# Rotary products of a local-attention loop: VectorE's two sine halves and GpSimd's cosine product in another order

## The chip, the cores and the metric

The kernel runs on one core of a Trainium2 chip. The metric is device time in microseconds of one execution, the median of three runs. The engines are TensorE (PE in the profile, its weight loads PEld), VectorE (DVE), ScalarE (ACT), GpSimd (POOL) and SyncE (SP), which issues the DMAs. Each engine works through its own list of instructions in order and waits on semaphores that the others raise.

## What is computed

Input is one sequence of 2048 tokens with 128 features, in float32. First comes causal attention with rotary positions over all tokens, a residual and a layer norm. Then come two layers (DEPTH = 2) of local attention and a gated feed-forward part, and a last residual and norm. The change touches only the two layers, and there the attention. The reference, cut to that part:

```python
def _layer(x, wqkv, qs, ksc, wo, lg, lb, w1, b1, w2, b2):
    h = shift_token(x)
    q, k, v = jnp.split(h @ wqkv, 3, axis=-1)
    q = l2norm(q) * qs
    k = l2norm(k) * ksc
    q, k = rotary_xpos(q, k)
    o = local_attention(q, k, v)
    x = x + o @ wo
    ...
def rotary_xpos(q, k):
    ...
    q = q * cos * scale + rotate_half(q) * sin * scale
    k = k * cos / scale + rotate_half(k) * sin / scale
    return (q, k)
```

There are 8 heads of 64 features, and the attention looks at a window of 64 tokens and the one before it. Queries and keys are each the sum of a cosine product and a sine product whose halves are swapped.

## The kernel before

The 2048 tokens are 16 tiles (TILES) of 128. In each layer the program first runs a **projection phase** over the 16 tiles, then an **attention loop** of steps t = -1 to 17, then the feed-forward part. T = 16 l + t numbers tiles through both layers, and u = t % 2 picks one of two buffers.

In the projection phase GpSimd stages the input of tile t+2 as a high and a low part (lines 417, 419), TensorE multiplies it by the weights (lines 639 to 641), ScalarE squares and saves (lines 869 to 883), and VectorE sums squares, inverts norms and saves the keys (lines 1154, 1160, 1166, 1148). All normalised rows lie in `qk_all`, with the heads of the queries first and those of the keys behind.

The rotary products are made ahead of the attention step that needs them:

- `times_sin` on VectorE, line 1182: two instructions per tile, h = 0 and h = 1, each 128 x 512. Each reads two tensors of SBUF (`qk_all`, `scaled`) and writes a half of every head into `ts` (whose one buffer lies in `big`, so that a row may name either). Each raises `s_ts` by one.
- `front` on GpSimd, line 430: one instruction per tile of 128 x 1024, also from two tensors of SBUF, into `tc`, which lies in `big`. It raises `s_tc` by one. Tiles 0 and 1 are made in the projection phase. For t >= 2 it first waits for `s_ts` to reach 2T+1, so for the first sine half of the same tile.
- `transposes` on TensorE, lines 658 and 659: transposes `tc` and `ts` of one side (keys, s = 1, or queries, s = 0) into one bank, so that their sum stands there. It waits for both sine halves and for `s_tc` to reach T+1.

The sum of both then goes through ScalarE (lines 890, 895) to `scores` on TensorE (line 681). VectorE adds the mask and takes the maximum of each head (`maximum`, eight instructions of line 1205), ScalarE takes exponentials (line 904), VectorE inverts their sums (`invert_sums`, line 1211), GpSimd multiplies by the inverse (line 453, 128 x 1024, called the normalisation below), TensorE transposes the probabilities (`transpose_probs`, line 692, in two halves), and `values` multiplies by the values (line 704). VectorE copies that out (`save_out`, line 1217), TensorE projects (`project_out`, line 713), and VectorE adds the residual (`residual`, line 1223, two instructions, each with one input in PSUM and one in SBUF).

In step t the lists are written by hand. VectorE: maximum(t), times_sin(t+2, half 0), save_out(t-2), residual(t-2), times_sin(t+2, half 1), invert_sums(t). GpSimd: front(t+2), normalisation(t). TensorE: scores(t), keys of t+1, values(t-2), queries of t+1, transpose_probs(t-1, first half), project_out(t-2), transpose_probs(t-1, second half). SyncE reloads the table `scaled` for the second layer when all products of the first have been made.

## Time and profile before

| what | us |
| --- | --- |
| median of 3 runs | 525.23 (524.93 to 525.99) |
| the profiled execution, whole | 526.67 |
| span from its first to its last instruction | 524.9 |
| busy: PE, ACT, DVE, POOL | 455.8, 356.9, 349.6, 263.9 |
| line 430, cosine products (32) | 77.0 |
| line 1182, sine halves (64) | 24.7 + 22.8 |
| line 453, normalisations (32) | 60.7 |

The profiled execution took 526.67 us, 1.44 us above the median of the runs, and 1.8 us of it lie outside its span. A row of the timeline gives the start, the duration, the engine, the line and what is written from what. In square brackets stands the idle time of the engine before it and who ended it. Durations on one engine overlap: a VectorE instruction of 0.69 us is followed by the next after 0.60 to 0.61. The granted clock of TensorE has a mean of 0.956 over the span.

### The profile page before, as it was taken

To read this page: it belongs to the slowest core of one execution; us is meant where nothing else is said; L and a number is where in the kernel's file an instruction comes from. 1 tells how busy PE (TensorE), PEld (TensorE's weight loads), DVE (VectorE), ACT (ScalarE), POOL (GpSimd) and SP (SyncE) were. 2 spreads that over 40 slices of the span, in tenths; PEclk is the share of its full clock that TensorE was granted. 3 is DMA by queue.
4 is the path that set the end of the run, shared out by engine and by line. 5 is a ranking of instruction groups with operands and counts; after the bars stand their busy time and mean duration, and the time that the engine had idled before them with its cause. 6 is when DMAs were issued, how large, how long until landed. Compare 5 with 4: busy or idle time off the path is not lost.

```text
span 524.9 us, 12235 instructions
## 1 busy us (share of the span) xinstructions
PE 455.8 (87%) x4284; PEld 365.9 (70%) x4284; DVE 349.6 (67%) x1117; ACT 356.9 (68%) x1001; POOL 263.9 (50%) x247
## 2 busy tenths in 40 slices
PE   6877889997997599999987998995799999987973
PEld 3555778886776588888864776774688888855652
DVE  2567544457899777777755464998677777645563
ACT  1433443342897888788886874996888887868664
POOL 6552340001235476666642465881866666550990
PEclk9889999998999999999999797999999999997996
DMA  8433400000232422222265000334122322210002
GB/s 248 142 87 60 83 0 1 1 2 0 81 127 97 148 84 83 81 84 82 82 155 88 0 2 20 121 121 125 39 87 87 83 82 83 84 41 0 0 2 81
DMA packets 42185, 37.71 MB, mean 72 GB/s; under 512 B 21986, under 2 KB 28428, under 8 KB 42124
## 3 DMA queue, kind: packets, MB, share of 16 engines
q1 hardware_dynamic: 42124, 36.92, 24.2%
q8 instruction: 35, 0.57, 0.5%
q14 instruction: 26, 0.21, 0.1%
HBM read 27.47 MB, written 9.44 MB: 70 GB/s over the span
## 4 chain that ended last, share of the span: by engine, by line
PE 38%; DVE 28%; ACT 13%; issue 6%; POOL 4%; DMA 1%; DVEq 0%; POOLq 0%; ACTq 0%
DVE big L1205 7%; PE ps L681 6%; PE ps L713 5%; PE ps L551 4%; PE ps L692 3%; DVE ss L1160 3%; DVE nmax L1045 3%; DVE ot L1217 2%; DVE ss L1154 2%; PE ps L571 2%; PE ps L769 2%; PE ps L564 2%; DVE big L1182 2%; DVE qk_all L1148 2%; PE ps L771 2%
## 5 line engine op out<-in xcount | busy, mean ns | idle before, releaser
L904 ACT ACTIVATE big<-big,smax 128x128 f32<-128x128 f32 x256 | 99.3, 390 | 19.8 <-DVE smax L1205 19.8
L430 POOL TENSOR_TENSOR big<-qk_all,scaled 128x1024 f32<-128x1024 f32 x32 | 77.0, 2406 | 52.7 <-DVE big L1182 34.8
L453 POOL TENSOR_TENSOR big<-big,sinv 128x1024 f32<-128x1024 f32 x32 | 60.7, 1897 | 37.5 <-DVE sinv L1211 37.5
L1205 DVE CUSTOM_DVE_ANT_0 big<-ps,mask,qinv 128x128 f32<-128x128 f32 x240 | 67.6, 347 | 4.0 <-PE ps L681 0.9
L658 PE MATMUL ps<-ident,big 128*128 128x128 f32 x256 | 62.1, 284 | 8.7 <-DVE big L1182 2.5
L904 ACT ACTIVATION_READ_ACCUMULATOR big<-big,smax 128x1 f32 x256 | 48.2, 188 | 0.0
L658 PEld LDWEIGHTS ps<-ident,big 128*128 128x128 f32 x256 | 36.0, 140 | 17.2 <-issue 10.7
L846 ACT ACTIVATE big<-ps,bias 128x129 f32<-128x129 f32 (+15 forms) x16 | 18.7, 1170 | 35.0 <-DVE bias L1048 35.0
L571 PE MATMUL ps<-qk_all,big 128*128 128x128 f32 x272 | 38.0, 285 | 5.1 <-DVE big L231 2.7
L417 POOL CAST hs_hi<-x 128x128 fp32r<-128x128 f32 x16 | 4.6, 290 | 75.1 <-DVE x L1088 55.0
L692 PE MATMUL ps<-ident,big 128*128 128x128 f32 x256 | 38.9, 274 | 3.4 <-POOL big L453 1.8
L681 PE MATMUL ps<-kring,qt 64*64 64x128 f32 x1024 | 35.3, 275 | 6.8 <-ACT qt L895 6.8
L910 ACT ACTIVATE big<-ps 128x512 f32<-128x512 f32 x64 | 37.7, 589 | 4.3 <-PE ps L692 4.1
L571 PEld LDWEIGHTS ps<-qk_all,big 128*128 128x128 f32 x272 | 33.8, 195 | 9.7 <-DVE big L231 4.2
L639 PE MATMUL ps<-wqkv_hi,hs_hi 128*128 128x512 f32 x96 | 40.4, 420 | 0.1
L713 PE MATMUL ps<-ot,wo 128*128 128x128 f32 x256 | 35.6, 282 | 4.8 <-DVE ot L1217 4.7
L713 PEld LDWEIGHTS ps<-ot,wo 128*128 128x128 f32 x256 | 31.3, 191 | 11.9 <-issue 11.8
L640 PE MATMUL ps<-wqkv_lo,hs_hi 128*128 128x512 f32 x96 | 39.4, 410 | 0.0
L641 PE MATMUL ps<-wqkv_hi,hs_lo 128*128 128x512 f32 x96 | 39.2, 408 | 0.0
L1045 DVE TENSOR_REDUCE nmax<-ps 128x1 f32<-128x129 f32 (+15 forms) x16 | 20.6, 1289 | 23.8 <-PE ps L554 20.0
L681 PEld LDWEIGHTS ps<-kring,qt 64*64 64x64 f32 x1024 | 27.7, 132 | 12.3 <-issue 9.0
L472 POOL TENSOR_TENSOR gu_lo<-big,gu_hi 128x512 fp32r<-128x512 f32 (+1 forms) x24 | 30.3, 1290 | 8.3 <-ACT gu_hi L962 8.2
(165 smaller groups left out, 1255.1 us busy)
## 6 DMA issues: line engine op xcount, KB each, us to landing
v_dram<-v_tmp SPq DMA_DIRECT2D x32, 256.0 KB, 2.0
vs<-v_dram SPq DMA_DIRECT2D x32, 256.0 KB, 2.8
vm<-v_dram SPq DMA_DIRECT2D x62, 128.0 KB, 3.1
scaled<-in_xpos SPq DMA_DIRECT2D x8, 512.0 KB, 6.6
qk_all<-in_rope SPq DMA_DIRECT2D x4, 512.0 KB, 8.9
wqkv<-in_w_qkv SPq DMA_DIRECT2D x2, 768.0 KB, 4.4
big<-in_x SPq DMA_DIRECT2D x4, 256.0 KB, 8.3
out<-qk_all SPq DMA_DIRECT2D x4, 256.0 KB, 2.3
```

What stands on the lines that cost most here:

```text
L430: g.tensor_tensor(tc[u].rearrange("p (s h) d -> p s h d", s=2), qk_all[:, t].rearrange("p (s h) d -> p s h d", s=2), scaled[:, 0, :, t:t + ...
L453: g.tensor_tensor(pr.rearrange("p (b k) -> p b k", b=8), sc[u].rearrange("p (b k) -> p b k", b=8), sinv[:, :, None].to_broadcast([P, 8, P] ...
L571: ins = mm(ps[:, 6 + i % 2, 0:P], ptb[:, lot % 2, P * a:P * (a + 1)], v1[:, k, :], start=k == 0, stop=k == i)
L639: mm(ps[:, 3 * u + a, :], hs_hi[:, u, :], wqkv_hi[:, part], start=True, stop=False)
L640: mm(ps[:, 3 * u + a, :], hs_hi[:, u, :], wqkv_lo[:, part], start=False, stop=False)
L641: mm(ps[:, 3 * u + a, :], hs_lo[:, u, :], wqkv_hi[:, part], start=False, stop=True).then_inc(s_proj, 1)
L658: mm(ps[:, bank, P * g:P * (g + 1)], cos[:, c:c + P], ident[:], is_transpose=True, start=True, stop=False)
L681: ins = mm(ps[w0:w1, score_bank(u, b), P * g:P * (g + 1)], qt[h0:h1, g, w], keys[h0:h1, g], start=True, stop=True, skip_group_check=True)
L692: ins = tr(ps[:, 4, P * a:P * (a + 1)], pr[:, c:c + P], ident[:])
L713: ins = mm(ps[:, 0, 0:P], wo[:, l, g, :], ot[:, g, :], start=g == 0, stop=g == PAIRS - 1)
L904: act_fn(sc[u][:, P * c:P * (c + 1)], sc[u][:, P * c:P * (c + 1)], ACT.Exp, scale=-1.0, bias=smax[:, u, c:c + 1], accum_out=ssum[:, c:c + ...
L1205: v.tensor_tensor_reduce(sc[u][:, P * c:P * (c + 1)], s, (mask2_first if t == 0 else mask2)[:].rearrange("p a k -> p (a k)"), scale=qinv[: ...
```

## The change

VectorE's order in a step changes, GpSimd's cosine product becomes two instructions with the keys first, its wait is for both sine halves and begins with tile 3, and each side's transposes wait for their own cosine half alone.

```diff
@@ block.sync
-                    sp.wait_ge(s_tc, TILES * (l + 1))
+                    sp.wait_ge(s_tc, 2 * TILES * (l + 1))
@@ block.gpsimd, front
-                    if t >= 2:
-                        pool.wait_ge(s_ts, 2 * T + 1)
+                    if t >= 3:
+                        pool.wait_ge(s_ts, 2 * T + 2)
                     pool.wait_ge(s_qs, T + 1)
                     pool.wait_ge(s_ks, T + 1)
                     after(pool, s_tt, 2 * (T - 1))
-                    g.tensor_tensor(tc[u].rearrange("p (s h) d -> p s h d", s=2), qk_all[:, t].rearrange("p (s h) d -> p s h d", s=2),
-                                    scaled[:, 0, :, t:t + 1, :].to_broadcast([P, 2, HEADS, DH]),
-                                    ALU.mult).then_inc(s_tc, 1)
+                    for s in (1, 0):
+                        heads = slice(HEADS * s, HEADS * (s + 1))
+                        g.tensor_tensor(tc[u][:, heads, :], qk_all[:, t, heads, :],
+                                        scaled[:, 0, s, t:t + 1, :].to_broadcast([P, HEADS, DH]),
+                                        ALU.mult).then_inc(s_tc, 1)
@@ block.tensor, transposes
                     pe.wait_ge(s_ts, 2 * T + 2)
-                    pe.wait_ge(s_tc, T + 1)
+                    pe.wait_ge(s_tc, 2 * T + (1 if s else 2))
@@ block.vector, step
+                    if t + 2 < TILES:
+                        times_sin(t + 2, T + 2, u, 1)
                     if t >= 2:
                         residual(t - 2, T - 2)
-                    if t + 2 < TILES:
-                        times_sin(t + 2, T + 2, u, 1)
                     if t < TILES:
                         invert_sums(t, T, u)
```

VectorE in a step of the attention loop, from the last maximum of a tile to the inverse of the sums, before. Line 1182 is a sine half, 1217 the copy out, 1223 the residual, 1211 the inverse.

```order
L1205 ISA smax 128x1
L1182 TENSOR_TENSOR big<-qk_all,scaled 128x16x32
L1217 COPY ot<-ps 128x512
L1223 TENSOR_TENSOR xb<-ps,x 64x128 x2
L1182 TENSOR_TENSOR big<-qk_all,scaled 128x16x32
L1211 RECIPROCAL sinv<-ssum 128x8
```

The same place after the change (lines stand two further down):

```order
L1207 ISA smax 128x1
L1184 TENSOR_TENSOR big<-qk_all,scaled 128x16x32
L1219 COPY ot<-ps 128x512
L1184 TENSOR_TENSOR big<-qk_all,scaled 128x16x32
L1225 TENSOR_TENSOR xb<-ps,x 64x128 x2
L1213 RECIPROCAL sinv<-ssum 128x8
```

The second sine half now stands ahead of the two residual instructions, directly behind the copy out.

GpSimd from the staging of the last tile of the projection phase into the attention loop, before, with the semaphores that each waits for: the cosine products of tiles 1 and 2, the normalisation of tile 0, the product of tile 3, the normalisation of tile 1.

```order
L419 TENSOR_TENSOR hs_lo<-x,hs_hi 128x128 [waits hs_high_staged]
L430 TENSOR_TENSOR big<-qk_all,scaled 128x1024 [waits k_saved,q_saved,tables_scaled]
L430 TENSOR_TENSOR big<-qk_all,scaled 128x1024 [waits k_saved,q_saved,qk_transposed,times_sin,tables_scaled]
L453 TENSOR_TENSOR big<-big,sinv 128x1024 [waits exp_inv]
L430 TENSOR_TENSOR big<-qk_all,scaled 128x1024 [waits k_saved,q_saved,qk_transposed,times_sin,tables_scaled]
L453 TENSOR_TENSOR big<-big,sinv 128x1024 [waits probs_transposed,exp_inv]
```

The same stretch after the change:

```order
L419 TENSOR_TENSOR hs_lo<-x,hs_hi 128x128 [waits hs_high_staged]
L432 TENSOR_TENSOR big<-qk_all,scaled 128x512 [waits k_saved,q_saved,tables_scaled]
L432 TENSOR_TENSOR big<-qk_all,scaled 128x512
L432 TENSOR_TENSOR big<-qk_all,scaled 128x512 [waits k_saved,qk_transposed,q_saved,tables_scaled]
L432 TENSOR_TENSOR big<-qk_all,scaled 128x512
L455 TENSOR_TENSOR big<-big,sinv 128x1024 [waits exp_inv]
L432 TENSOR_TENSOR big<-qk_all,scaled 128x512 [waits k_saved,q_saved,qk_transposed,times_sin,tables_scaled]
L432 TENSOR_TENSOR big<-qk_all,scaled 128x512
L455 TENSOR_TENSOR big<-big,sinv 128x1024 [waits probs_transposed,exp_inv]
```

Each product is two rows, of which the second waits for nothing, and the product of tile 2 no longer waits for `times_sin`.

## Rows read from the trace of the kernel before

**Rows 1.** Chain of waits, one step of layer 0: start, us, what.
```profile
250.61 0.61 DVE big L1182
251.21 0.61 DVE ot L1217
251.96 1.13 PE ps L713 x8
...
253.53 1.10 PE ps L681 x32
```

**Rows 2.** Timeline, DVE, the same step: start, us, what, [idle before].
```profile
250.52 0.69 DVE L1182 TENSOR_TENSOR big<-qk_all,scaled 128x512 f32<-128x512 f32 x1
251.13 0.68 DVE L1217 COPY ot<-ps 128x512 f32<-128x512 f32 x1
253.12 0.61 DVE L1223 TENSOR_TENSOR xb<-ps,x 64x128 f32<-64x128 f32 x2 [1.31 <-PE ps L713]
253.77 0.69 DVE L1182 TENSOR_TENSOR big<-qk_all,scaled 128x512 f32<-128x512 f32 x1
...
254.70 0.35 DVE L1205 CUSTOM_DVE_ANT_0 big<-ps,mask,qinv 128x128 f32<-128x128 f32 x1
...
256.88 0.69 DVE L1182 TENSOR_TENSOR ts<-qk_all,scaled 128x512 f32<-128x512 f32 x1
```

**Rows 3.** Timeline, POOL, the same step.
```profile
251.35 2.36 POOL L430 TENSOR_TENSOR big<-qk_all,scaled 128x1024 f32<-128x1024 f32 x1 [1.15 <-DVE big L1182]
254.65 1.90 POOL L453 TENSOR_TENSOR big<-big,sinv 128x1024 f32<-128x1024 f32 x1 [0.95 <-DVE sinv L1211]
```

**Rows 4.** Timeline, PE, the same step and the next.
```profile
251.96 1.13 PE L713 MATMUL ps<-ot,wo 128*128 128x128 f32 x8 [0.17 <-DVE ot L1217]
...
254.51 0.33 PE L658 MATMUL ps<-ident,big 128*128 128x128 f32 x1
...
257.55 0.60 PE L692 MATMUL ps<-ident,big 128*128 128x128 f32 x4
```

**Rows 5.** Timeline, DVE, head of the attention in layer 0, then in layer 1.
```profile
163.43 2.10 DVE L1182 TENSOR_TENSOR big<-qk_all,scaled 128x512 f32<-128x512 f32 x1
...
170.92 0.68 DVE L1182 TENSOR_TENSOR ts<-qk_all,scaled 128x512 f32<-128x512 f32 x1
...
173.62 0.35 DVE L1205 CUSTOM_DVE_ANT_0 big<-ps,mask_first,qinv 128x128 f32<-128x128 f32 x1 [1.18 <-PE ps L681]
...
175.80 1.29 DVE L1182 TENSOR_TENSOR big<-qk_all,scaled 128x512 f32<-128x512 f32 x2
178.20 0.20 DVE L1211 RECIPROCAL sinv<-ssum 128x8 f32<-128x8 f32 x1 [1.11 <-ACT big L904]
...
180.45 1.86 DVE L1182 TENSOR_TENSOR ts<-qk_all,scaled 128x512 f32<-128x512 f32 x2
...
354.63 2.11 DVE L1182 TENSOR_TENSOR big<-qk_all,scaled 128x512 f32<-128x512 f32 x1
```

**Rows 6.** Timeline, POOL, head of the attention in layer 0.
```profile
162.57 2.41 POOL L430 TENSOR_TENSOR big<-qk_all,scaled 128x1024 f32<-128x1024 f32 x1
176.62 2.69 POOL L430 TENSOR_TENSOR big<-qk_all,scaled 128x1024 f32<-128x1024 f32 x1 [11.64 <-DVE big L1182]
179.27 1.90 POOL L453 TENSOR_TENSOR big<-big,sinv 128x1024 f32<-128x1024 f32 x1
```

**Rows 7.** Timeline, PE, head of the attention in layer 0.
```profile
170.19 0.27 PE L659 MATMUL ps<-ident,big 128*128 128x128 f32 x1
...
179.45 0.30 PE L658 MATMUL ps<-ident,big 128*128 128x128 f32 x1 [1.58 <-POOL big L430]
```

**Rows 8.** Timeline, POOL, a pair of 128x512 products in the first attention.
```profile
14.51 1.27 POOL L377 TENSOR_TENSOR gu_hi<-v_tmp,qt_hi 128x512 fp32r<-128x512 f32 x1 [2.44 <-ACT qt_hi L826]
15.74 1.27 POOL L377 TENSOR_TENSOR gu_lo<-v_tmp,hn_hi 128x512 fp32r<-128x512 f32 x1
```

**Rows 9.** Page, costliest groups: out<-in xcount | busy, mean ns | idle before, releaser.
```profile
L472 POOL TENSOR_TENSOR gu_lo<-big,gu_hi 128x512 fp32r<-128x512 f32 (+1 forms) x24 | 30.3, 1290 | 8.3 <-ACT gu_hi L962 8.2
```

## The prediction, made before the changed kernel was run

> **What bounds the kernel now.** I read the chain of waits first, then the timelines of the engines in one step of the attention loop, then the two heads of that loop, since only there do the moved instructions stand. In the loop the chain goes round once per step: a sine half, the copy out, project_out, the second half of the probability transposes, the scores [rows 1], and from there through eight maxima to the next sine half. VectorE's first maximum stands at 254.70 us and the next first sine half at 256.88, so 2.18 us later; the first sine halves of two steps stand at 250.52 and 256.88, which is a period of **6.36 us** [rows 2]. The reader is to see that the second sine half (253.77) is not on this ring: it sits behind the residual, which waited 1.31 us for TensorE [rows 2]. Nor is GpSimd: it ends its product at 253.71 and its normalisation at 256.55 [rows 3]. TensorE is idle for only 0.17 us ahead of project_out [rows 4], so it is a second ring just below the first.
>
> The one coupling that matters is between VectorE's sine halves and GpSimd. At 162.57 GpSimd starts the product of tile 1 and is busy until 164.98 [rows 6]; VectorE's sine half of 163.43 takes 2.10 us, not 0.69, and ends at 165.53 [rows 5], 0.55 after GpSimd. Layer 1 has the same (2.11) [rows 5]. The other way round, the product of 176.62, begun while two sine halves ran until 177.09, takes 2.69 us, not 2.36 [rows 3, 5, 6]. The copy, the residual and the maxima, which have at most one input in SBUF, keep their length beside GpSimd [rows 2, 3]. So a sine half and a GpSimd instruction that reads SBUF exclude one another, for whole instructions. A blocked sine half ends 0.55 after GpSimd, a free one 0.69 after its start: it loses nothing if GpSimd ends at most 0.14 after its start.
>
> **Part 1: the steady step.** The second sine half moves ahead of the residual. It now starts at 251.13 + 0.61 = 251.74, one spacing behind the copy, and ends at 252.43, inside the 1.31 us in which VectorE waited for project_out [rows 2]. Its cost is nothing; the cover left is 0.6 us, and were it gone the residual, which frees nothing on the ring, would slip. The residual stays at 253.12, where TensorE releases it. The inverse, now right behind the residual, moves up a little, but this gives nothing: GpSimd is not free then (below), and the maxima wait for the scores of 253.53 anyway [rows 1, 2]. The keys' transposes (254.51) come 0.98 us behind the scores' start [rows 1, 4] and then as before, since the sine half that ended at 254.46 was just in time: worth 0 to 0.1 us to TensorE, which only makes its 0.17 us of idle time longer.
>
> GpSimd pays. Its product started 0.83 us after the start of the first sine half (250.52 to 251.35) [rows 2, 3]; it now starts 0.83 after the second, at 252.57. The pair is not shown by this trace; the nearest row is a pair of 128x512 products whose second starts 1.23 behind the first and takes 1.27, so **2.50 us** against 2.36 [rows 3, 8]. Its lower end is 2.36, for it handles the same elements. Its upper end is 1.29 + 0.14 + 1.29 = 2.72, from the slower group of that size [rows 9] and the 0.14 us that a product starts after the sine half that released it [rows 2, 3]. I take 2.50. The keys' half is ready at 253.8, 0.7 ahead of their transposes (254.51) [rows 4]. A normalisation that finds its inputs ready starts 0.04 before the product's end (179.27 against 179.31) [rows 6], so now at 252.57 + 2.46 = 255.03 instead of 254.65, and ends at 256.93 with its 1.90 [rows 3]. TensorE wants it at 257.55 [rows 4]: 0.6 to spare. But VectorE's next sine half wants SBUF at 256.88, and loses nothing up to 256.88 + 0.14 = 257.02. Spare: **0.09 us**. As a ring: sine to second sine 1.22, to the product 0.83, pair 2.46, normalisation 1.90, less 0.14, is 6.27 us against 6.36. So the steady step, of which 12 in each layer carry a product with this wait (tiles 4 to 15), costs 0, by a hair.
>
> **Part 2: the sine half of tile 0.** The product of tile 1 is now two instructions. The first ends at 162.57 + 1.27 = 163.84 [rows 6, 8]. If VectorE, waiting since 163.43, goes in between, it ends at 163.84 + 0.55 = 164.39 instead of 165.53 [rows 5]: 1.14 us earlier, on an engine whose next instructions are on the chain. The second half of the product waits, ends at about 165.5, and nobody needs it before the keys of tile 1. **Gain 1.14 per layer.** If GpSimd goes on at once, the sine half ends at 162.57 + 2.50 + 0.55 = 165.62, a loss of 0.09.
>
> The Trainium skill ("SBUF — State Buffer", section Who interferes with whom) states that a two-input VectorE instruction and a GpSimd one that reads SBUF block each other fully and that whoever issues first has the ports for the whole instruction. That agrees with [rows 5, 6]; read for the gap between two halves it speaks for VectorE, which issued at 163.43, ahead of the second half's 163.80, while no row here shows such a gap. By it this part is worth the 1.14, and by the other reading it costs 0.09.
>
> **Part 3: the product of tile 2.** Without the wait for the sine half it starts once tile 0 is transposed (170.19 + 0.27 = 170.46) [rows 7], at about 170.53 instead of 176.62 [rows 6], in the earlier clock of before. That is 0.4 ahead of the sine half of tile 1 at 170.92 [rows 5], which ends at 170.53 + 1.27 + 0.55 = 172.35 (before 171.60); the second product half then runs to 173.48 and blocks the other sine half until 174.03. VectorE's next small operation ends at about 174.15, so the first maximum moves from 173.62, where it had waited 1.18 for the scores [rows 5], to 174.20: **a loss of 0.58**. In return the keys of tile 2, which stood at 179.45 after 1.58 us of waiting for GpSimd [rows 7], come right behind the scores, at 178.4. The normalisation of tile 0, held up to 179.27 by that product [rows 6], starts right behind the first inverse, which goes from 178.20 to 178.78 and takes 0.20 [rows 5], so at 179.05: 0.2 ahead, of which ScalarE, later with its own exponentials, passes on about 0.1 (an estimate). The sine halves of tile 3 (180.45, 1.86 for two) [rows 5] run free, the product of tile 3 follows at 182.5, the normalisation of tile 1 at 185.0 to 186.9, and this blocks the sine half of tile 4 by 0.2. At the first project_out I come out 0.07 later than before. So the shifts nearly cancel: +0.07 per layer, 0 to 0.4 by how the small gaps fall. With GpSimd holding both halves the first maximum comes at 174.5 and the same count gives +0.37.
>
> **The rest.** The product of tile 0 lengthens GpSimd's list by 0.14 in the projection phase, where VectorE sets the pace: 0. SyncE's wait counts to double and ends before the table is loaded: 0.
>
> **Sum.** Two layers of -1.14 + 0.07 are -2.1 us. The profiled execution of 526.67 would become 524.6; the median of 525.23 becomes **523.1**.
>
> **The rivals.** (a) GpSimd keeps the ports between its halves. Then each layer has +0.09 and +0.37, in all +0.9: 526.1. For it: the second half is queued with nothing to wait for. Against: VectorE's request is older, and the product of 176.62 let the sine half under way finish first [rows 5, 6]. (b) GpSimd's ring takes over in the steady step, which ends **slower**. It decides at a pair above 2.50 + 0.09 = 2.59 us. At the upper end of 2.72 each of 24 steps loses 0.13, which is 3.1, and the heads lose some 0.2 more per layer: 525.23 - 2.1 + 3.1 + 0.4 = 526.6, and up to 527.5 if the 0.14 of tolerance is half used. For it: a margin of 0.09 rests on sums of six durations. Against: the durations repeat within 0.01. (c) The product of tile 2 does not get in the way of tile 1's sine halves, because its start slips behind them. Then the 0.58 is saved and the normalisation of tile 0 comes 0.8 earlier: about -0.6 more per layer, 521.9. (d) The 1.14 is real but gone by the first project_out, since ScalarE or TensorE comes last at the head: about 525.
>
> **How the numbers follow.** Forecast -2.1 (523.1, its own range 522.4 to 524.1): 0.58. (a) 0.15, (b) 0.10, (c) 0.07, (d) 0.10. The range of 522.0 to 526.3 takes in (a), (c) in part and (d), and leaves out most of (b) and the rest of (c), under 0.2. A measurement here tells 0.2%, 1.05 us, from no change: faster is below 524.2, slower above 526.3. Forecast and (c) give faster, less a little for their edge: 0.61; (b) and a third of (a) give slower: 0.14; the rest, (d) and most of (a), is same: 0.25.
>
> **What would show it.** In the timeline of the changed kernel the first sine half of tile 0 at 163.4 and 354.6 less its shift takes about 0.96 us: part 2 right; 2.2: (a). The first maximum of tile 0 against its scores shows the 0.58. In the steady step the period stays at 6.36, the pair shows 2.50, and the first sine half stays at 0.69; were it longer, the step's period grows and (b) holds. The keys of tile 2 no longer wait for GpSimd. I am wrong if the sine half of tile 0 stays at 2.1, or if the period moves by over 0.05.

## The result, and the profile after

The changed kernel takes 521.0 us in the median of 20 runs (518.9 to 524.9), against 525.3 (524.1 to 527.3) for the kernel before on the same chip: ratio **0.9923**, 95% interval 0.9905 to 0.9940. The forecast was 523.1, in a range of 522.0 to 526.3, so the sign was right and the size was off: -4.3 us in the medians (-4.0 by the ratio) where -2.1 was counted. Three more comparisons, told below with the experiments, gave 0.995, 0.9939 and 0.9925.

Every line number of the changed kernel is 2 higher than in the rows ahead of the prediction. VectorE in the head of layer 0, against [rows 5]:

```profile
160.93 0.98 DVE L1184 TENSOR_TENSOR big<-qk_all,scaled 128x512 f32<-128x512 f32 x1
...
167.31 1.53 DVE L1184 TENSOR_TENSOR ts<-qk_all,scaled 128x512 f32<-128x512 f32 x1
168.76 0.24 DVE L1168 RECIPROCAL rn<-rn 128x16 f32<-128x16 f32 x1
168.93 1.60 DVE L1184 TENSOR_TENSOR ts<-qk_all,scaled 128x512 f32<-128x512 f32 x1
170.44 0.21 DVE L1198 TENSOR_SCALAR qinv<-rn 128x128 f32<-128x128 f32 x1
170.69 0.35 DVE L1207 CUSTOM_DVE_ANT_0 big<-ps,mask_first,qinv 128x128 f32<-128x128 f32 x1
```

GpSimd at the same place, against [rows 6]:

```profile
160.08 2.99 POOL L432 TENSOR_TENSOR big<-qk_all,scaled 128x512 f32<-128x512 f32 x2
167.03 2.95 POOL L432 TENSOR_TENSOR big<-qk_all,scaled 128x512 f32<-128x512 f32 x2 [3.96 <-PE ps L661]
176.41 1.90 POOL L455 TENSOR_TENSOR big<-big,sinv 128x1024 f32<-128x1024 f32 x1 [6.43 <-DVE sinv L1213]
```

Three things are to be seen. The sine half of tile 0 lasts 0.98 us instead of 2.10, and the pair that it interrupts is stretched from 2.50 to 2.99: VectorE did get in between the two halves. Tile 2's product starts at 167.03, 0.28 ahead of tile 1's first sine half, and that half and the next now last 1.53 and 1.60 us (0.68 and 0.63 before). And the first maximum follows right behind them, with no wait on TensorE: it stands 3.38 us behind the first of these halves (170.69 - 167.31), where it stood 2.70 behind (173.62 - 170.92).

The keys of tile 2 on TensorE no longer wait for GpSimd, against the 1.58 us of [rows 7]:

```profile
174.70 1.10 PE L683 MATMUL ps<-kring,qt 64*64 64x128 f32 x32 [0.78 <-ACT qt L897]
175.74 0.33 PE L660 MATMUL ps<-ident,big 128*128 128x128 f32 x1
```

The steady step on VectorE, against [rows 2]:

```profile
247.77 0.69 DVE L1184 TENSOR_TENSOR big<-qk_all,scaled 128x512 f32<-128x512 f32 x1
248.37 0.68 DVE L1219 COPY ot<-ps 128x512 f32<-128x512 f32 x1
248.97 0.68 DVE L1184 TENSOR_TENSOR big<-qk_all,scaled 128x512 f32<-128x512 f32 x1
250.37 0.61 DVE L1225 TENSOR_TENSOR xb<-ps,x 64x128 f32<-64x128 f32 x2 [0.72 <-PE ps L715]
251.27 0.20 DVE L1213 RECIPROCAL sinv<-ssum 128x8 f32<-128x8 f32 x1 [0.29 <-ACT big L906]
...
254.12 0.68 DVE L1184 TENSOR_TENSOR ts<-qk_all,scaled 128x512 f32<-128x512 f32 x1
```

and on GpSimd, against [rows 3] and [rows 8]:

```profile
249.78 2.50 POOL L432 TENSOR_TENSOR big<-qk_all,scaled 128x512 f32<-128x512 f32 x2 [1.98 <-issue]
252.25 1.89 POOL L455 TENSOR_TENSOR big<-big,sinv 128x1024 f32<-128x1024 f32 x1
```

The second sine half fills 0.6 of the 1.31 us ahead of the residual. The pair takes 2.50 us, as its row in the first attention had it, and the normalisation ends at 254.14, just as the next sine half starts (254.12, undisturbed at 0.68). The period is 254.12 - 247.77 = 6.35 us. The chain of waits in the step has the members of [rows 1]:

```profile
247.85 0.60 DVE big L1184
248.46 0.61 DVE ot L1219
249.07 0.14 issue
249.20 1.13 PE ps L715 x8
250.33 0.44 PE ps L694 x4
250.77 1.10 PE ps L683 x32
```

**Where the time went.** The starts of a few VectorE instructions (milestones of its timeline) cut an execution into stretches; "attention" reaches from the first sine half of tile 0 to the first operation of the feed-forward part (line 1260 before, 1262 after). In us, for two profiled executions of each kernel ("again" is e5_before_again and e5_after_again, told below):

| stretch | before | before, again | after | after, again |
| --- | --- | --- | --- | --- |
| launch to end of the first attention's statistics | 124.35 | 123.31 | 122.76 | 122.71 |
| layer 0, first sum of squares to first sine half | 31.09 | 30.16 | 30.18 | 31.21 |
| layer 0, tile 0's first sine half to its second | 4.16 | 4.17 | 3.04 | 3.05 |
| layer 0, tile 1's first sine half to first maximum | 2.70 | 2.69 | 3.38 | 3.38 |
| layer 0, first maximum to first copy out | 13.63 | 13.63 | 13.93 | 13.08 |
| layer 0, 12 steady steps | 75.98 | 76.01 | 75.85 | 75.86 |
| layer 0, attention in all | 122.20 | 122.23 | 121.91 | 121.07 |
| layer 0, feed-forward to layer 1's first sum | 37.45 | 36.79 | 36.90 | 36.45 |
| layer 1, attention in all | 121.97 | 123.49 | 121.41 | 122.52 |
| layer 1, feed-forward to the end | 48.30 | 48.08 | 47.79 | 48.05 |
| span | 524.9 | 521.9 | 519.2 | 520.6 |

In layer 0 the kernel before has 122.2 us each time, and the changed one 121.07 where TensorE had its full clock all through. That is -1.13: -1.12 (sine half of tile 0), +0.68 (tile 1's), -0.55 (what follows up to the first copy out), -0.12 (twelve steady steps), and small change. Layer 1 is at full clock in the first execution before (121.97) and in no profiled execution of the changed kernel, so its entries in the table mix the schedule with the clock. Much of the rest of the 5.7 us between the first and the third column lies where the change moves nothing: 1.59 of it before the two layers have even begun. These stretches also differ between two executions of one kernel.

What differs there is TensorE's granted clock. The view by windows shows it (columns: window, its length, busy time and count of PE, PEld, DVE, ACT and POOL, granted clock, DMA share, GB/s). The kernel before, for the time up to the first sum of squares of layer 0, the feed-forward part of layer 0, and the end:

```profile
0.00:132.34 132.34, 109.81 (x658) 87.74 (x659) 72.72 (x173) 48.08 (x85) 40.35 (x64) 0.95 0.24 62
285.63:323.08 37.45, 32.89 (x118) 24.15 (x119) 19.73 (x29) 23.95 (x37) 20.33 (x19) 0.84 0.00 1
476.60:524.90 48.30, 33.92 (x128) 24.86 (x128) 25.66 (x70) 29.93 (x53) 25.43 (x21) 0.80 0.07 22
```

The changed kernel in its best profiled execution (e10_after_fourth, span 517.7), with the head of layer 0 as its second row:

```profile
0.00:130.19 130.19, 107.55 (x658) 85.60 (x659) 74.42 (x173) 48.20 (x85) 40.41 (x64) 0.97 0.24 63
161.34:184.20 22.86, 16.11 (x214) 13.43 (x213) 19.68 (x71) 17.74 (x60) 11.36 (x8) 1.00 0.34 111
282.43:318.80 36.37, 30.52 (x119) 22.09 (x120) 19.74 (x29) 23.95 (x37) 20.35 (x19) 0.95 0.00 1
470.13:517.70 47.57, 31.95 (x128) 23.66 (x128) 25.64 (x70) 30.04 (x53) 25.41 (x21) 0.85 0.07 23
```

The same matmuls of the feed-forward part (118 or 119 records) are busy 32.89 us at a mean clock of 0.84 and 30.52 us at 0.95. The stretch lasts 37.45 or 36.37 us.

### The profile page after: what moved, and what is told of

Same layout as the page of the kernel before. It is cut to its first block, busy times and chain, and to the rows that moved or that the text cites. A ratio compares the mean times of both kernels' runs of the same rounds, so it can differ in the third digit from the quotient of the medians.

```text
span 519.2 us, 12267 instructions
## 1 busy us (share of the span) xinstructions
PE 453.6 (87%) x4284; PEld 364.5 (70%) x4284; DVE 349.4 (67%) x1117; ACT 356.3 (69%) x1001; POOL 268.4 (52%) x279
## 4 chain that ended last, share of the span: by engine, by line
PE 41%; DVE 28%; ACT 10%; issue 6%; POOL 4%; DVEq 1%; POOLq 0%; ACTq 0%
DVE big L1207 7%; PE ps L715 6%; PE ps L683 6%; PE ps L553 4%; PE ps L694 3%; DVE ot L1219 3%; DVE nmax L1047 3%; PE ps L573 2%; ACT big L906 2%; PE ps L771 2%; DVE ss L1162 2%; PE ps L566 2%; DVE ts L1184 2%; DVE ss L1156 2%; PE ps L772 2%
## 5 line engine op out<-in xcount | busy, mean ns | idle before, releaser
L432 POOL TENSOR_TENSOR big<-qk_all,scaled 128x512 f32<-128x512 f32 x64 | 82.3, 1307 | 58.8 <-issue 47.8
L660 PE MATMUL ps<-ident,big 128*128 128x128 f32 x256 | 64.7, 292 | 3.9 <-DVE ts L1184 1.5
L660 PEld LDWEIGHTS ps<-ident,big 128*128 128x128 f32 x256 | 37.1, 145 | 11.8 <-issue 8.1
L694 PE MATMUL ps<-ident,big 128*128 128x128 f32 x256 | 38.8, 274 | 4.9 <-POOL big L455 3.1
L573 PE MATMUL ps<-qk_all,big 128*128 128x128 f32 x272 | 37.3, 281 | 5.1 <-DVE big L231 2.7
L642 PE MATMUL ps<-wqkv_lo,hs_hi 128*128 128x512 f32 x96 | 38.1, 397 | 0.0
L694 PEld LDWEIGHTS ps<-ident,big 128*128 128x128 f32 x256 | 29.5, 141 | 7.9 <-POOL big L455 5.5
```

Source lines behind the costliest of these rows:

```text
L432: g.tensor_tensor(tc[u][:, heads, :], qk_all[:, t, heads, :], scaled[:, 0, s, t:t + 1, :].to_broadcast([P, HEADS, DH]), ALU.mult).then_inc ...
L573: ins = mm(ps[:, 6 + i % 2, 0:P], ptb[:, lot % 2, P * a:P * (a + 1)], v1[:, k, :], start=k == 0, stop=k == i)
L642: mm(ps[:, 3 * u + a, :], hs_hi[:, u, :], wqkv_lo[:, part], start=False, stop=False)
L660: mm(ps[:, bank, P * g:P * (g + 1)], cos[:, c:c + P], ident[:], is_transpose=True, start=True, stop=False)
L694: ins = tr(ps[:, 4, P * a:P * (a + 1)], pr[:, c:c + P], ident[:])
```

## The experiments

**Two halves of the story, each alone.** e1 keeps the kernel before and only halves the products of tiles 0 and 1, those that stand ahead of the loop:

```diff
-                    g.tensor_tensor(tc[u] ..., ALU.mult).then_inc(s_tc, 1)
+                    if t < 2:
+                        for s in (1, 0):
+                            ... # 128x512, as in the change
+                                            ALU.mult).then_inc(s_tc, 1)
+                    else:
+                        g.tensor_tensor(tc[u] ..., ALU.mult).then_inc(s_tc, 2)
-                    pe.wait_ge(s_tc, T + 1)
+                    pe.wait_ge(s_tc, 2 * T + (1 if s else 2))
```

> The kernel before with one part of the change alone: the cosine products of tiles 0 and 1 in two instructions, keys first. All other products stay whole and wait as before. Theory P (ports): the sine half of tile 0 gets in between the halves in both layers (0.97 us long instead of 2.10), so 2 x 1.13 = 2.3 us faster at the same granted clock, ratio about 0.9957. Theory C (clock): whatever else is measured, in this run and in the changed kernel, goes with the mean granted clock; the changed kernel's 4.0 us are about 2.2 of schedule and the rest of clock, so this run lies at -2.3 with 0.956 of clock and at up to -4 with 0.967. Theory S (schedule alone): the 4.0 us come from all parts together, this part gives 2.3 and the clock's mean does not matter.

Measured: 523.5 us, ratio 0.9961 [0.9936, 0.9987], as Theory P had it. The sine half of tile 0 lasts 1.00 us in both layers, tile 1's two stay at 0.68 and 0.63. From tile 0's first sine half to its second it is 3.06 us instead of 4.16.

e2 is the converse, the whole change but with whole products for tiles 0 and 1 (`if t >= 2:` around the two halves, otherwise one operation that raises `s_tc` by 2):

> The changed kernel, with the cosine products of tiles 0 and 1 again as one instruction each. Theory P: loses the 2.3 us, so the sine half of tile 0 takes 2.1 us again and the kernel is at about 523.3 if the rest of the change keeps what it gives (-1.8), ratio 0.9965. If the rest gives nothing by schedule, and the clock is as before, the ratio is 1.000. Theory S: 0.9965 at any clock.

Measured: 524.7 us, ratio 1.0004 [0.9974, 1.0033]. Its sine half of tile 0 is back at 2.09, and tile 1's are at 1.53 and 1.60 in layer 0. In layer 1 tile 2's product came 1.02 us behind tile 1's first sine half, which lasts 0.68. So the counted gain hangs on part 2, and parts 1 and 3 together come to zero within 1.7 us, which is what this comparison can tell.

**Tile 2's product and its wait.** e3 and e4 put a wait back, for the sines of tile 2 or for those of tile 1:

```diff
-                    if t >= 3:
-                        pool.wait_ge(s_ts, 2 * T + 2)
+                    if t >= 2:
+                        pool.wait_ge(s_ts, 2 * T + 2)                      # e3
+                        pool.wait_ge(s_ts, 2 * T + (2 if t >= 3 else 0))   # e4, in its place
```

> The changed kernel, with the wait for both sine halves put back for the cosine product of tile 2. The sine halves of tile 1 run free (two of 0.6 instead of 1.5 us), and the first maximum is released by the scores again. By the rows, the product of tile 2 starts at about +1.5 us behind the first maximum's end, its first half 1.25 later, and the normalisation of tile 0 comes 0.5 later than in the kernel before. Theory P with my count of part 3 (zero net): 0.3 to 0.5 us slower per layer than the changed kernel at the same clock. Theory C: the stretch at half clock that the changed kernel shows in the transposes of tile 1 (170.6 to 173.9) may be gone, which gives 0.8 per layer back, so no slower or even faster.

> The changed kernel, with the cosine product of tile 2 waiting for the sine halves of tile 1 alone, so that it blocks neither of them and still ends before the first inverse. Theory P: the 0.58 us by which the first maximum was late are saved, and the normalisation of tile 0 follows the first inverse at once: 0.6 to 0.9 us faster per layer than the changed kernel, so 1.2 to 1.8 in all, about 519.5. Theory C: in addition the stretch at half clock in the head may be gone; the difference is read at equal clock. If the head is held by another engine, it is level with the changed kernel.

Measured: e3 522.2, ratio 0.9954 [0.9931, 0.9977]; e4 521.4, ratio 0.9924 [0.9900, 0.9949]. In both, the sine halves of tile 1 are back at 0.68 and 0.63. The first maximum in layer 0 hardly gained from that here (3.33 and 3.31 us behind the half, against 3.38): in both executions TensorE ran tile 0's last work at half its clock just then (169.3 to 172.7 us). Here is e4:

```profile
168.96 1.73 PE L683 MATMUL ps<-kring,qt 64*64 64x128 f32 x32 [1.91 <-ACT qt L897]
170.62 0.47 PE L660 MATMUL ps<-ident,big 128*128 128x128 f32 x1
170.89 0.42 PE L661 MATMUL ps<-ident,ts 128*128 128x128 f32 x1
```

against 1.10 for the same 32 matmuls in the row of the changed kernel above. So this execution does not price the wait. The same kernel follows twice more below.

**Is the result itself firm?** The changed kernel and the kernel before, each against the kernel before:

> The changed kernel once more, beside the kernel before. Theory C: 521 to 521.5 us at a mean clock of about 0.965; at equal clock it is only 0.6 us (0 to 1.2) ahead of the kernel before. Theory S: about -4 us at any clock, so -4 also where the two clocks agree.

> The kernel before once more, on the chip and in the same rounds as the three that follow, so that its granted clock can be set against theirs. Theory C (clock): its mean granted clock is about 0.953, a good hundredth below the changed kernel's 0.965, and a hundredth goes with about 2.6 us, as within the runs of one kernel. Theory S (schedule): the clocks of the two kernels have the same mean, and 0.965 against 0.953 was chance of the chip or of the hour. Ratio 1.000 by both.

Measured: changed 523.4, ratio 0.9950 [0.9933, 0.9968]; before against itself 1.0005 [0.9981, 1.0029]. The gain is there, and is here 2.6 us rather than 4.0. The mean granted clock of the runs was 0.964 against 0.953. Neither theory has this: C expected 521 to 521.5 us at that clock, S a gain of 4 at any clock. In this profiled execution the sine half of tile 0 in layer 1 shows how narrow the gap is that it must meet. VectorE and GpSimd:

```profile
350.03 1.78 DVE L1184 TENSOR_TENSOR big<-qk_all,scaled 128x512 f32<-128x512 f32 x1
```

```profile
348.71 2.54 POOL L432 TENSOR_TENSOR big<-qk_all,scaled 128x512 f32<-128x512 f32 x2
```

In the first profiled execution the two stood like this:

```profile
350.00 0.69 DVE L1184 TENSOR_TENSOR big<-qk_all,scaled 128x512 f32<-128x512 f32 x1
```

```profile
348.79 3.05 POOL L432 TENSOR_TENSOR big<-qk_all,scaled 128x512 f32<-128x512 f32 x2
```

A sine half that starts 1.21 us behind the pair (350.00 - 348.79) runs free and pushes the second product half back. One that starts 1.32 us behind it lasts 1.78, since the second product half, seen by itself, had started 0.06 us earlier:

```profile
349.97 1.28 POOL L432 TENSOR_TENSOR big<-qk_all,scaled 128x512 f32<-128x512 f32 x1
```

In the six profiled executions of the changed kernel there are twelve such heads. In nine the sine half was waiting ahead of the gap and lasts 0.97 to 1.00; the others, all in layer 1, have 0.69, 1.57 and 1.78. In these three VectorE was late already: it waited for ScalarE ahead of the sum of squares before the sine half, as here in e5_after_again:

```profile
347.88 0.69 DVE L1156 TENSOR_REDUCE ss<-big 128x8 f32<-128x512 f32 x1 [0.38 <-ACT big L871]
```

So the length of the sine half alone does not tell what was saved. From the sum of squares two before it to the one behind it the four executions of the kernel before take 6.31 or 6.32 us. The nine heads take 5.20, the one with 0.69 takes 5.25, and those with 1.78 and 1.57 take 6.46 and 6.43: there the gain of 1.12 is gone. Why ScalarE was late is not shown. It also happened in e8_loop_only, whose product is whole.

**The order alone, with one product.** e6 is the kernel before with the new order on VectorE and one product that waits for both sine halves:

```diff
-                        pool.wait_ge(s_ts, 2 * T + 1)
+                        pool.wait_ge(s_ts, 2 * T + (2 if t >= 3 else 1))
-                    if t >= 2:
-                        residual(t - 2, T - 2)
                     if t + 2 < TILES:
                         times_sin(t + 2, T + 2, u, 1)
+                    if t >= 2:
+                        residual(t - 2, T - 2)
```

> The kernel before with one part of the change alone: VectorE's second sine half ahead of the residual sums, and the cosine product, still one instruction, waiting for both halves from tile 3 on (for tile 2 as before). By the rows the product now starts at 252.57 instead of 251.35 and takes 2.36, so it ends at 254.93, 0.4 us behind the keys' transposes of 254.51. The steady step then goes round as scores, product, keys: theory P expects the keys' transposes 0.4 to 0.6 later, TensorE's 0.17 us of idle time used up, and the period 0.2 to 0.4 us longer, 2.5 to 10 us slower in all. If the period stays at 6.36, the halves in the loop were not needed, and the result is 0 at equal clock.

Measured: 528.8, ratio 1.0063 [1.0035, 1.0091]. The twelve steady steps take 77.56 us in layer 0 and 77.47 in layer 1 (75.98 and 75.68 before). Every second step or so is 6.55 us instead of 6.36. (Its profiled execution is the slow end of its runs, with 532.05 us, since TensorE passed the head of layer 1 at its low clock; the steady steps are not touched by that.) In the groups by line, the transposes of line 658 stand idle 16.9 us in e6,

```profile
L658 PE MATMUL ps<-ident,big 128*128 128x128 f32 x256 | 64.9, 292 | 16.9 <-issue 9.6 <-DVE big L1182 2.6 <-DVE qk_all L1148 2.4
```

8.7 us in the kernel before,

```profile
L658 PE MATMUL ps<-ident,big 128*128 128x128 f32 x256 | 62.1, 284 | 8.7 <-DVE big L1182 2.5 <-DVE qk_all L1148 2.5 <-POOL big L430 1.9
```

and 3.9 us in the changed kernel:

```profile
L660 PE MATMUL ps<-ident,big 128*128 128x128 f32 x256 | 64.7, 292 | 3.9 <-DVE ts L1184 1.5 <-DVE big L1184 1.3 <-DVE qk_all L1150 1.2
```

In e6's timelines the likely reason is seen in one step: the product ends at 243.92, and the keys' transposes start at 244.02, behind 0.26 us of idle time for which the profile names no releaser. The two rows are GpSimd's and TensorE's:

```profile
241.55 2.37 POOL L430 TENSOR_TENSOR big<-qk_all,scaled 128x1024 f32<-128x1024 f32 x1 [2.13 <-issue]
```

```profile
244.02 0.30 PE L658 MATMUL ps<-ident,big 128*128 128x128 f32 x1 [0.26 <-issue]
```

So the order alone costs the loop some 3.4 us over both layers, and the split takes this cost away. That it does so by the keys' half, ready 1.1 us sooner (2.37 - 1.27), is read from these rows; two halves with the queries first were not run. The prediction had that half ready 0.7 ahead of need, and the steady step at zero.

**Can the clock be bought?** e7 is the kernel before with extra TensorE work whose result nobody reads (products of the identity with itself, up to 16 in a row) at places where it idled: among the transposes of tiles 4, 8 and 12 that end the first stage, twice at the end of the attention loop of each layer, and ahead of the last group of the feed-forward part of layer 0:

```diff
+            def extra(n, bank):
+                for _ in range(n):
+                    mm(ps[:, bank, 0:P], ident[:], ident[:], start=True, stop=True)
```

> The kernel before, with additional 128x128 products of the identity by itself on TensorE, written to a free bank, in three places where it waits and which come ahead of stretches at half clock: between the transposes of x0, around the variances at the start of the feed-forward part, and ahead of the last gated product of the first layer. Nothing reads them. Theory C: the stretches at half clock at 127 to 134, 287 to 294 and 318 to 325 us become shorter or go, the mean clock rises by 0.005 to 0.02 and the time falls by 1 to 4 us though work was added. Theory S: time as before or up to 1 us more, since the additional products fill waits only.

Measured: 525.5, ratio 1.0025 [0.9990, 1.0059]. The mean granted clock rose to 0.968, more than in the changed kernel, and the time did not fall by the 1 to 4 us that Theory C expected. The view by windows shows low stretches in the heads of both layers, which the kernel before passes at 1.00 in its first profiled execution:

```profile
165.00:175.00 10.00, 7.75 (x64) 6.84 (x64) 7.81 (x28) 6.55 (x19) 0.16 (x1) 0.66 0.63 194
356.00:366.00 10.00, 7.76 (x64) 6.84 (x64) 7.76 (x29) 6.49 (x18) 0.00 (x0) 0.66 0.49 144
```

The one in layer 0 is new: all four executions of the kernel before pass that head at full clock. The one in layer 1 is not, for the kernel before has it too in its later executions. This is e9_before_look_1:

```profile
356.00:366.00 10.00, 7.61 (x64) 6.70 (x64) 7.82 (x28) 6.44 (x18) 0.00 (x0) 0.66 0.47 143
```

Against the mean of these four, e7's execution reaches the layers 1.5 us sooner and is 1.0 us shorter in the two projection phases, but 0.9 longer in the attention of layer 0 and 1.2 longer in the feed-forward part of layer 0 (38.28), where work was added. So a higher mean clock is by itself no gain; it matters where the stretches at 1.2 GHz fall.

**The change in its two places.** The head alone (tiles 0 to 2 as in the change, the rest as before) and the loop alone (from tile 3 on as in the change), beside the whole, all on one chip:

```diff
+                    if t < 3:      # head only; "t >= 3" in loop only
+                        for s in (1, 0):
+                            ... # two halves, each raises s_tc by 1
+                    else:
+                        g.tensor_tensor(tc[u] ..., ALU.mult).then_inc(s_tc, 2)
```

> The change for tiles 0 to 2 alone: their cosine products in two halves and tile 2's without its wait; from tile 3 on one operation, the old wait and the old order. Theory 1 (the schedule): everything that the change gains stands in the head, -1.1 us per layer, so -2.2 us, ratio 0.996, and as much as the whole change at an equal granted clock. Theory 2 (TensorE's clock through the steady steps): the head gives -2.2 and the mean granted clock stays at before's 0.953 to 0.957, so this kernel stays behind the whole change by 0.5 to 2 us. Theory 3 (the clock through the head, where TensorE waits 1.58 us less for the keys of tile 2 and reaches the loop in another state): this kernel shows the whole change's mean clock, 0.964, and its whole gain, ratio 0.992 to 0.995.

> The change from tile 3 on alone: tiles 0 and 1 whole, tile 2 whole with its old wait, the rest as in the change. Theory 1 (the schedule): ratio 1.000 within 0.002, a steady step of 6.35 us as before. Theory 2 (TensorE's clock through the steady steps): the mean granted clock rises from 0.953 to about 0.964, and the time falls by 0.5 to 2 us though no stretch at full clock is shorter, ratio 0.996 to 0.999. Theory 3 (the clock through the head): mean clock 0.953, ratio 1.000.

> The whole change once more, beside its two parts on one chip. Theory 1: ratio 0.9945 to 0.996, which is the sum of the two parts. Theories 2 and 3: ratio 0.992 to 0.995 with a mean granted clock about 0.011 above before's, the extra over theory 1 being the clock's.

Measured: head 523.9, ratio 0.9969 [0.9946, 0.9992], mean clock of its runs 0.961; loop 525.2, ratio 0.9991 [0.9971, 1.0010], clock 0.954; whole 522.9, ratio 0.9939 [0.9916, 0.9962], clock 0.964; the kernel before 525.6, clock 0.953. The head alone gives 1.6 of the whole change's 3.2 us here, and two thirds of the rise of the clock. Theory 1's 0.996 and 1.000 lie in the two intervals. Theory 2 is out, since the loop alone leaves the clock where it was. Theory 3 has the direction right and less than its size. The whole is not told apart from its parts taken together (0.9969 times 0.9991, so 0.9960).

> The whole change with one wait: tile 2's product waits for the sines of tile 1, as in e4_wait_for_tile1, here beside the whole change in the same rounds. By the stretches at full clock this saves the blocked sine halves of tile 1 (1.53 and 1.60 us against 0.68 and 0.63), so it should be 0.3 us per layer faster than the whole change, ratio to it 0.999. If the two were equal, the head's loss of part 3 is hidden behind something else.

Measured: 521.0, ratio 0.9905 [0.9872, 0.9939]. Here TensorE had its full clock in both heads, and the first maximum waits for the scores again, as before the change:

```profile
167.28 0.68 DVE L1184 TENSOR_TENSOR ts<-qk_all,scaled 128x512 f32<-128x512 f32 x1
167.88 0.24 DVE L1168 RECIPROCAL rn<-rn 128x16 f32<-128x16 f32 x1
168.04 0.63 DVE L1184 TENSOR_TENSOR ts<-qk_all,scaled 128x512 f32<-128x512 f32 x1
...
169.97 0.35 DVE L1207 CUSTOM_DVE_ANT_0 big<-ps,mask_first,qinv 128x128 f32<-128x128 f32 x1 [1.18 <-PE ps L683]
```

It stands 2.69 us behind the half, and the first copy out follows 13.08 us behind it, as in the changed kernel at full clock: the 0.68 is saved whole, where 0.3 per layer was expected. The attention takes 120.40 us in layer 0 and 120.36 in layer 1, against 122.20 and 121.97 before (both at full clock), so 3.4 us less in all.

**Do the other stretches differ for good?** Two more profiled executions of each kernel, on one chip:

> The kernel before, for another sample of its stretches. Theory 1 (the granted clock falls in other places in each execution, and the change only happens to be profiled at good ones): the stretches that the change leaves alone (up to the end of the first stage, the projection, the feed-forward layer) scatter by 1 to 2 us and overlap those of the changed kernel. Theory 2 (the change shifts the clock for good): from the first sine half to the attention's end of each layer before is longer by 1.1 us at full clock, and the projection and feed-forward stretches of before are longer by 0.3 to 1 us each in nearly every execution.

> The whole change, for another sample. Theory 1: attention of each layer 0.9 to 1.5 us shorter than before's, the other stretches spread over the same range as before's. Theory 2: the other stretches shorter as well in nearly every execution, 1 us in all.

> As e9_before_look_1: with the two of the earlier comparisons, four executions of the kernel before. By theory 1 the end of the first stage scatters between 122.1 and 124.8 us; by theory 2 it stands above 123 each time.

> As e9_after_look_1: five executions of the whole change with this one. By theory 1 the end of the first stage scatters between 122.1 and 124.8 us as before's does; by theory 2 it stands near 122.7 each time but the one at 124.6 that has been seen.

Measured: 525.1 and 525.6 before, 523.9 and 525.1 changed. The end of the first stage stands at 124.16 and 124.69 before, at 123.00 and 124.66 in the changed kernel. Over all profiled executions, it lies between 123.3 and 124.7 in four executions of the kernel before, and between 122.2 and 124.7 in six of the changed one. They overlap, as theory 1 says. Over these executions, time lost to the low clock, as length times one minus the granted clock, in us (the view rounds the clock to 0.01, so a value is good to 0.7 in the first stage and 0.2 elsewhere):

| | before, 4: mean (range) | changed, 6: mean (range) |
| --- | --- | --- |
| first stage | 5.6 (3.9 to 6.6) | 4.8 (3.9 to 6.6) |
| projection phases, both layers | 0.5 (0 to 1.6) | 1.1 (0 to 2.2) |
| head and loop, both layers | 2.6 (0 to 3.5) | 2.5 (1.6 to 3.4) |
| feed-forward, layer 0 | 5.4 (5.2 to 6.0) | 3.3 (1.8 to 5.2) |
| feed-forward to the end, layer 1 | 9.0 (8.1 to 9.7) | 7.7 (6.9 to 9.2) |
| attention in all, both layers, us | 245.0 | 243.1 |
| span, us | 523.5 | 521.2 |

The feed-forward part of layer 0 stands out: below 3.8 in five of six executions of the changed kernel, above 5.1 in all four before. It is 3.75 with the head alone and 5.99 with the loop alone, one execution each, which would fit a cause in the head. But e3, whose tiles 0 and 1 are the changed kernel's, loses 5.2 there, and e6, whose head is the kernel before's, 3.3. So what moves these low stretches is not shown. Nor does the length follow the lost time: the feed-forward part of layer 0 takes 36.4 us where 1.8 is lost (twice), 37.3 to 37.4 where 3.4 to 3.7 is lost (three times), and 36.8 to 37.2 where 5.2 is lost (four times); the means are 37.1 before and 37.0 changed. The spans differ by 2.2 us, of which the attention is 1.9. The rest nearly cancels: the changed executions reach layer 0 0.8 us sooner, are 1.0 longer in the two projection phases, and 0.2 and 0.4 shorter in the feed-forward part of layer 0 and from that of layer 1 to the end.

**Both versions once more, in the same rounds:**

> The whole change with tile 2's product waiting for the sines of tile 1. At full clock its stretch from the first sine half of layer 0 to the end of that layer's attention is 120.4 us against 121.07 in the whole change and 122.2 before, so over two layers 3.6 us shorter than before and 1.35 shorter than the whole change: ratio to before 0.993, and 0.9974 to the whole change. If the granted clock swallows it, the two are equal.

> The whole change beside it. If the first comparison's 0.9923 was partly a good draw of the clock, this gives 0.994 to 0.996 again; by a lasting effect of the clock it gives 0.992 to 0.994.

Measured: with the wait 521.0, ratio 0.9922 [0.9891, 0.9953]; changed 522.4, ratio 0.9925 [0.9902, 0.9949]. This comparison does not tell the two apart. Over all comparisons the changed kernel has a mean of 522.15 us (55 runs, clock 0.965), with the wait for tile 1 it is 521.18 (20 runs, clock 0.962), and the kernel before 525.61 (119 runs beside them, clock 0.953). Single runs scatter by 1.4 to 1.7 us, so the wait's 1.0 us is likely but not firm. The count at full clock says 1.35.

## Why the prediction was off, point by point

- **Part 2, the sine half of tile 0 (-1.14 per layer): right.** 0.98 us against a predicted 0.96, and -1.12 in layer 0. With e1 and e2 it is shown that the gain hangs on these halves. Rival (a), GpSimd keeping the ports between its halves, is out, and so is (d): the attention of layer 0 as a whole is shorter by 1.13. The Trainium skill ("SBUF — State Buffer", section Who interferes with whom) has whoever issues first take the ports for the whole instruction. The trace agrees as the prediction read it: a half that was waiting got in 0.40 us ahead of the second product half (160.93 against 161.33 in layer 0), and one that started 0.06 behind it had to wait. What the prediction did not see is that layer 1 does not always have VectorE waiting: with ScalarE late just ahead, two of six profiled executions gain nothing there.
- **Part 3 (+0.07 per layer): right in kind, the terms a little larger.** The start of tile 2's product ahead of tile 1's sine half, the 1.53 and 1.60 us of the two, and a first maximum without a wait are as described; its delay is 0.68 and not 0.58. The 0.1 is all in the product's start, 0.28 us ahead of the sine half where 0.39 was counted; from there the two halves end where the working puts them. In one of twelve heads (layer 1 of e8_after_third) the product came 1.37 us behind the sine half, which is rival (c). What comes back up to the first copy out is 0.55 where 0.51 was counted. Net +0.13. e8_tile1_wait_again shows that the loss was avoidable and rival (c)'s saving real: 0.7 in layer 0, once the product waits for tile 1's sines.
- **Part 1, the steady step (0): right.** The pair is at the chosen 2.50 us, the period at 6.35, twelve steps at 75.86 against 75.98. Rival (b) fell with the pair. e6 shows that the cost it feared is near: with the order changed and the product whole, the loop does grow by 3.4 us, and the rows point to TensorE's keys, not to the normalisation. A slip in that rival's sum changes nothing: half of the 0.14 over 24 steps is 1.7, so 528.3 and not 527.5.
- **"Two layers of -1.14 + 0.07 are -2.1 us": the step that failed is "The rest", which set every stretch outside these to 0.** By the stretches at full clock the schedule gives -1.13 in layer 0. For layer 1 the same terms give -1.12 + 0.68 - 0.55 - 0.05 = -1.04, an estimate, since the middle two are layer 0's; e8_head_only and e1, which do pass layer 1 at full clock, have 120.91 and 120.92 there against 121.97. That is -2.2 in all, or some -1.8 with the two heads that gained nothing. The runs show -3.5 in the mean of four comparisons, and -4.3 in the first. So the terms that the prediction counted are there, and beside them stands some 1.3 us for which it had no term. What is found to differ beside the schedule is TensorE's granted clock. It was 0.953 in the mean of the kernel before, in runs that go from 0.943 to 0.962, and within one kernel a run with a mean clock higher by 0.01 is 2.7 us shorter (a common slope through all runs of all kernels here; they scatter by 1.0 us about it). The changed kernel's runs have 0.965. The low stretches were there to be seen: the view by windows of that trace has 0.84 in the feed-forward part and 0.80 at the end. The prediction neither priced them nor let its range reach for them: its lower end of 522.0 stands on rival (c) alone.
- **How much of the extra is the clock's own, and by what way, stays open.** For it speak: the mean clock was higher in each of the three comparisons that have it for both kernels, and the head alone brought two thirds of the rise. Against a plain reading of the slope speaks its size: 0.012 of clock would be 3.3 of the 3.5 us, and leave 0.2 for a schedule whose stretches show 2.2. So do e7, where the clock rose further and the time did not fall, and e6, with 0.961 and a time longer by what its steady steps show. The profiled executions, four and six, differ by just 2.2 us, about the counted sum, but their clocks differ by 0.006 (0.957 and 0.963) where those of all runs differ by 0.012. The other 1.3 us stand only in runs whose trace was not taken, and no stretch can be named for them. The 4.3 of the first comparison was in part a good draw.

## What to carry to other kernels

Where VectorE and GpSimd exclude one another in SBUF, halving GpSimd's instruction is worth up to half its length to a VectorE instruction that is already waiting, and costs GpSimd 0.14 us (1.12 and 0.14 here, with a product of 2.36); but an earlier start of GpSimd elsewhere puts the same block in front of another one, so let it wait for the VectorE instructions on the chain and not only for its inputs. When work is put off in a ring without slack, make first what is used first, since the order alone can lose what order and split together keep. And a range for a kernel whose TensorE falls to its low clock for a tenth of the time needs a term for where these stretches fall, even if the change touches none of them; 1 to 2 us is an estimate from the 1.3 that was left over here.

## What the runs showed of the hardware that was not expected

- Two GpSimd instructions back to back leave a gap that a waiting VectorE instruction gets (0.98 us, pair at 2.99). One that started 1.21 us behind the start of the pair, 0.04 ahead of the second half, ran free at 0.69; one that started 1.32 behind it, 0.06 after the second half, lasted 1.78 us.
- The clock's low stretches in the feed-forward part of layer 0 cost 1.8 to 5.2 us of lost clock in six executions of one kernel, though the program there is the same each time, and the length of the part does not follow them: 36.4 us with 1.8 lost, 37.3 to 37.4 with 3.4 to 3.7, 36.8 to 37.2 with 5.2 (both kernels).
- Added TensorE work raised the mean clock from 0.953 to 0.968 and won no time. The head of layer 0, at full clock in all four executions of the kernel before, then had a low stretch (0.66 over ten us) and its attention took 0.9 us more.
